# Half of an image's mix moved from the convolution stage of the next image to the first projection of the image after it, and the masks of both tap halves applied by one operation

## The edit

For images 1 to 6, the convolution stage of image n mixes only the first 16 chunks of image n-1, one for each eight channels, with two slots of `xr` in place of four. The other 16 chunks are mixed in the first projection of image n+1, one for each two of its chunks, in the two `yst` buffers; GpSimd issues their loads and stores, and waits for a store to land before it loads the buffer again. Image 7's convolution still mixes all of image 6, and image 7's own mix stays at the end of the kernel. The block's output is written into the output tensor itself, which replaces the internal tensor. The second part of the tap sums is loaded at the end of the first projection, into another buffer. In the convolution, the high and low halves of the taps lie side by side, so that the three masking operations take both halves (4608 or 896 elements a partition) in place of one (2304 or 448).

```diff
+LATE = NCH // 2
...
+            def half_step(n, j, q, first, more):
+                sp.wait_ge(x_used, n * XQ + j * 2 + (NCH + CX + 1 + q))
+                sp.sem_inc(passed["sp"], 1)
+                sp.dma_start(image(n - 1, j * 2 + q), xr[q]).then_inc(out_done[q], 16)
+                if q == 0 and not first:
+                    load_half(n, j, 1, True)
+                if q == 1 and more:
+                    load_half(n, j + 1, 0, True)
+                if more:
+                    load_enhanced_half(j + 1, q)
...
# GpSimd
+            def late_load(n, k):
+                if k >= 2:
+                    pool.wait_ge(late_out[k % 2], (n - 2) * YL + 16 * (k // 2))
+                    pool.sem_inc(passed["pool"], 1)
+                pool.dma_start(yst[k % 2], image(n - 2, LATE + k)).then_inc(y_in[k % 2], 16)
+                px = slice((LATE + k) * CHUNK, (LATE + k + 1) * CHUNK)
+                pool.dma_start(enh_late[k % 2][0:2 * M, :], e_flat[:, px]).then_inc(el_in[k % 2], 16)
+                pool.dma_start(enh_late[k % 2][2 * M:3 * M, :], e_flat[0:M, px]).then_inc(el_in[k % 2], 16)
+
+            def late_store(n, k):
+                pool.wait_ge(late_done, (n - 2) * LATE + (k + 2))
+                pool.sem_inc(passed["pool"], 1)
+                pool.dma_start(image(n - 2, LATE + k), yst[k % 2]).then_inc(late_out[k % 2], 16)
+
+            def phase_a(n):
...
+                for k in range(2):
+                    late_load(n, k)
+                for k in range(LATE):
+                    late_store(n, k)
+                    if k + 2 < LATE:
+                        late_load(n, k + 2)
...
# VectorE
+            def late_mix(n, k):
+
+                dve.wait_ge(late_ready, (n - 2) * LATE + (k + 1))
+                dve.wait_ge(y_in[k % 2], (n - 2) * YL + 16 * (k // 2 + 1))
+                dve.sem_inc(passed["dve"], 1)
+                for h in range(KH):
+                    ins = V.tensor_tensor(yst[k % 2][:, h, :], ps[6 + h][:, :], yst[k % 2][:, h, :], ALU.add)
+                ins.then_inc(late_done, 1)
...
                     chunk(n, c // 8, c % 8, more=c < NCH - 2)
+                    if late and c % 2:
+                        late_mix(n, c // 2)
...
-                V.tensor_tensor(vlo, v_at, vhi[i], ALU.subtract).then_inc(v_low, 1)
-
-            def place(i, h, v):
-
-                V.tensor_tensor(toep[i][:, h, :, 0:T1].rearrange("p c (e f) -> p c e f", e=3),
-                                v.unsqueeze(2).to_broadcast([P, VCH, 3, VEL]),
-                                k["mask1"][:].unsqueeze(1).to_broadcast([P, VCH, 3, VEL]), ALU.mult)
+                V.tensor_tensor(vlo[i], v_at, vhi[i], ALU.subtract).then_inc(v_low, 1)
+
+            def place(i):
+
+                table = toep[i].rearrange("p h c f -> p (h c) f")
+                V.tensor_tensor(table[:, :, 0:T1].rearrange("p k (e f) -> p k e f", e=3),
+                                vhl[i].unsqueeze(2).to_broadcast([P, 2 * VCH, 3, VEL]),
+                                k["mask1"][:].unsqueeze(1).to_broadcast([P, 2 * VCH, 3, VEL]), ALU.mult)
...
# TensorE
+            def late_mix(n, k):
+
+                pe.wait_ge(el_in[k % 2], (n - 2) * EL + 32 * (k // 2 + 1))
+                pe.wait_ge(late_done, (n - 2) * LATE + (k + 1))
+                pe.sem_inc(passed["pe"], 1)
+                for h in range(KH):
+                    mm = T.matmul(ps[6 + h][:, :], wol[:, h * P:(h + 1) * P], enh_late[k % 2], start=True, stop=True)
+                mm.then_inc(late_ready, 1)
...
                         chunk(n, c // 8, c % 8)
+                        if late and c % 2:
+                            late_mix(n, c // 2)
...
-                        if mix and c % 4 == 2:
+                        if mix == FULL_MIX and c % 4 == 2:
                             mix_group(n, jj * 2 + i, c // 4)
+                        if mix == HALF_MIX and c % 8 == 6:
+                            half_group(n, jj * 2 + i, c // 8)
```

More of the change, by code:

```diff
@@ L22 @@
 GST = 8
+LATE = NCH // 2
+NO_MIX, HALF_MIX, FULL_MIX = range(3)
 PAD = 3
@@ L57 @@
 HB = 2 * NOH
-WORK5 = 2 * 16 * NBINS
+WORK5 = 2 * 16 * NBINS + 384
 PW_SCALE = 64.0
@@ L151, in build @@
         wtap = work5[:, 0:TAPS]
-        vlo = work5[:, TAPS:TAPS + VCH * VEL].rearrange("p (c f) -> p c f", c=VCH)
-        assert TAPS + VCH * VEL <= pwm_at
-        vhi = [work3[:, 2 * G + i * VCH * VEL:2 * G + (i + 1) * VCH * VEL].rearrange("p (c f) -> p c f", c=VCH) for i in range(2)]
+        assert TAPS + 2 * VCH * VEL <= pwm_at
+        both = [work3[:, 2 * G:2 * G + 2 * VCH * VEL], work5[:, TAPS:TAPS + 2 * VCH * VEL]]
+        vhl = [v.rearrange("p (k f) -> p k f", k=2 * VCH) for v in both]
+        vhi, vlo = ([v[:, h * VCH:(h + 1) * VCH, :] for v in vhl] for h in range(2))
         assert 2 * G + 2 * VCH * VEL <= t3
@@ L160, in build @@
         enh_hl = work4[:, :].rearrange("p (t m x) -> p t m x", t=2, m=M)
+        enh2 = sb("enh2", [3 * M, 2 * CHUNK], F16)
+        enh_late = [enh2[:, i * CHUNK:(i + 1) * CHUNK] for i in range(2)]
         enh_in = [work4[0:3 * M, 2 * i * CHUNK:2 * (i + 1) * CHUNK] for i in range(2)]
@@ L170, in build @@
         gst += [yst2[:, i * OUT3:(i + 1) * OUT3] for i in range(4)]
-        tap_sum = [spare[:, 0:TAPS0], yst2[:, 0:TAPS - TAPS0]]
+        tap_sum = [spare[:, 0:TAPS0], xr2[0].rearrange("p h x -> p (h x)")[:, 0:TAPS - TAPS0]]
         pwT = spare[:, TAPS0:TAPS0 + 3 * C].rearrange("p (q c) -> p q c", q=3)
@@ L246, in build @@
         mix_ready = sem("mix_ready")
+        late_ready, late_done = sem("late_ready"), sem("late_done")
+        y_in, el_in = [sem(f"y_in{i}") for i in range(2)], [sem(f"el_in{i}") for i in range(2)]
+        late_out = [sem(f"late_out{i}") for i in range(2)]
         passed = {e: sem("passed_" + e) for e in ("sp", "pool", "act", "dve", "pe")}
@@ L254, in build @@
         GI, OI = 16 * P // GST, 16 * NCH // XSLOTS
+        YL, EL = 16 * LATE // 2, 32 * LATE // 2
         J4 = NCH // 4
@@ L277, in build, with image @@
         left_right = [picked(ps[u][:, :], 0, (PERIOD, GROUPS), (VEL + 4, 2), (1, 4)) for u in range(CR)]
+        e_flat = e_dram.rearrange("m y x -> m (y x)")
+        def image(n, c):
+            return out_d[bass.ds(n, 1), :, :, bass.ds(c * CHUNK, CHUNK)].rearrange("n h p x -> p (n h) x")
         def conv_groups(ap):
@@ L301, in phase_a @@
                 if onehots:
[L302 to L309, removed]
+                    for s in range(4):
+                        load_x(n, 0, 0, s)
+                        if s < 2:
+                            load_onehot(n, s)
+                    for c in range(4, NCH):
                         load_x(n, 0, c // 4, c % 4)
-                        if c % 2 == 0 and c < HB:
+                        if c % 2 == 0 and c // 2 < NOH:
                             load_onehot(n, c // 2)
-                with sp.Fori((HB + 2) // 4 if onehots else 0, J4) as j:
-                    for s in range(4):
-                        load_x(n, 0, j, s)
+                else:
+                    with sp.Fori(0, J4) as j:
+                        for s in range(4):
+                            load_x(n, 0, j, s)
                 sp.wait_ge(hb_ready, n * NCH + (NCH + CX))
@@ L320, in phase_a @@
                 sp.dma_start(tap_sum[0], t["taps"][:, 0:TAPS0]).then_inc(taps_in, 16)
+                sp.dma_start(tap_sum[1], t["taps"][:, TAPS0:TAPS]).then_inc(taps_in, 16)
                 sp.dma_start(pwT, t["pwT"]).then_inc(taps_in, 16)
@@ L340, in load_y @@
                 sp.sem_inc(passed["sp"], 1)
-                sp.dma_start(xr[s], y_dram[:, :, bass.ds((j * 4 + s) * CHUNK, CHUNK)].rearrange("h p x -> p h x"))\
-                    .then_inc(x_in[s], 16)
+                sp.dma_start(xr[s], image(n - 1, j * 4 + s)).then_inc(x_in[s], 16)
             def store_out(n, j, s):
@@ L347, in store_out, with store_enhanced @@
                 sp.sem_inc(passed["sp"], 1)
-                sp.dma_start(out_d[bass.ds(n - 1, 1), :, :, bass.ds((j * 4 + s) * CHUNK, CHUNK)]
-                             .rearrange("n h p x -> p (n h) x"), xr[s]).then_inc(out_done[s], 16)
-            def start_mix(n, gated):
+                sp.dma_start(image(n - 1, j * 4 + s), xr[s]).then_inc(out_done[s], 16)
+            def store_enhanced(n, late):
+                if late:
+                    sp.wait_ge(late_done, (n - 2) * LATE + (LATE + 1))
+                    sp.sem_inc(passed["sp"], 1)
                 for i in range(2):
@@ L354, in start_mix @@
                     sp.sem_inc(passed["sp"], 1)
-                for s in range(2):
-                    load_y(n, 0, s, False)
                 sp.wait_ge(l_dve, (n - 1) * LD + LD)
@@ L363, in start_mix @@
                 sp.sem_inc(passed["sp"], 1)
+            def start_mix(n, gated):
+                store_enhanced(n, gated)
                 for i in range(2):
@@ L368, in start_mix, with load_half, load_enhanced_half, start_half @@
                     sp.sem_inc(passed["sp"], 1)
```

(179 more changed lines are left out.)

3 lines of the change are left out of this document (1 added, 2 removed).

## What the kernel has to compute

```python
def layer0(x, ...):                     # 8 images, 256 channels, 128 x 128
    h = einsum('bchw,oc->bohw', x, pw1_w) + pw1_b          # first projection
    scores = sigmoid(relu(h.mean((2, 3)) @ fc1_w.T + fc1_b) @ fc2_w.T + fc2_b)
    ...                                 # mask of the 128 best scores, offsets from relu(h)
    sel = (relu(h) * mask)[:, :128]
    for ksz, base in ((3, dw3), (5, dw5), (7, dw7)):
        w = base[:128] * (1 + scale) + shift               # taps of each image
        outs.append(depthwise_conv(sel, w))
    return einsum('bchw,oc->bohw', concat(outs), pw_w[:, :384]) + pw_b + x
def layer1(x, w_in, w_out):
    x_proj = einsum('bchw,mc->bmhw', x, w_in)              # 16 maps
    f = fftshift(fft2(x_proj)); ...     # histogram of angles, two peaks, gain map
    x_enh = ifft2(ifftshift(f * gain)).real
    return x + einsum('bmhw,cm->bchw', x_enh, w_out)       # "the mix"
return layer1(layer0(x))
```

## Baseline

| | us |
|---|---|
| median of 3 runs | 4521.46 |
| lowest, highest | 4520.09, 4528.42 |
| the profiled execution, its own time | 4521.71 |
| its span in the trace | 4519.9 |

### Profiler output for the unedited kernel

The page is one execution under the profiler, slowest core; times in us unless marked ns, Lnnn a source line. Parts: engine busy times, 40 slices in busy tenths (PEclk is TensorE's granted clock), DMA queues, the critical chain, the costliest instruction groups (busy, mean ns, idle before and its releaser), DMA issues.

```text
span 4519.9 us, 105047 instructions
## 1 busy us (share of the span) xinstructions
PE 3794.8 (84%) x31008; PEld 2497.6 (55%) x31008; DVE 3274.9 (72%) x5949; ACT 2788.0 (62%) x4521; POOL 1538.9 (34%) x1416
## 2 busy tenths in 40 slices
PE   7799979799797987879979889797897888887962
PEld 4684557545575455754567445673466735566440
DVE  5785679766796767966679567895679955797653
ACT  5677656575575755756657566566656666665730
POOL 1336213371143702446024450335403262132610
PEclk9899999999898999999989999899998999999975
DMA  5369739995499944999459984699847997389949
GB/s 163 114 192 375 252 107 312 327 392 192 124 325 329 384 167 146 328 340 353 162 175 336 352 325 143 208 341 354 294 136 235 334 368 261 119 283 325 380 142 305
DMA packets 736261, 1186.40 MB, mean 262 GB/s; under 512 B 120574, under 2 KB 386223, under 8 KB 735952
## 3 DMA queue, kind: packets, MB, share of 16 engines
q1 hardware_dynamic: 686800, 1144.60, 73.3%
q0 software_dynamic: 49152, 37.87, 3.8%
HBM read 666.27 MB, written 478.15 MB: 253 GB/s over the span
## 4 chain that ended last, share of the span: by engine, by line
PE 29%; issue 26%; POOL 14%; DVE 14%; SPq 7%; DMA 5%; ACT 3%; POOLq 0%; DVEq 0%; ACTq 0%
POOL work L537 13%; PE ps L1322 8%; PE ps L1234 5%; SPq L386 3%; PE ps L1218 3%; DVE work L922 2%; DVE work L773 2%; DMA work<-conv_out 2%; PE ps L1223 2%; PE ps L1241 2%; DMA out<-xr 2%; PE ps L1377 1%; DVE work L927 1%; PE ps L1230 1%; POOL ends L518 1%
## 5 line engine op out<-in xcount | busy, mean ns | idle before, releaser
L1322 PE MATMUL ps<-work,arena 128*128 128x384 f16 x3072 | 1045.2, 340 | 118.7 <-DVE work L927 54.6
L502 POOL DMA_DIRECT2D ends<-arena x384 | 210.2, 550 | 2027.0 <-DVE arena L782 1191.7
L1377 PE MATMUL ps<-work,pwh 128*128 128x512 f16 x3072 | 735.7, 383 | 183.2 <-issue 124.5
L1322 PE MATMUL ps<-work,side 128*128 128x224 f16 x3072 | 805.8, 262 | 2.7 <-ACT side L599 1.3
L1322 PE MATMUL ps<-work,ends 128*128 128x192 f16 x3072 | 763.7, 249 | 0.0
L978 DVE SCALAR_TENSOR_TENSOR yst<-ps,xr 128x512 f32<-128x512 f32 x512 | 329.9, 686 | 547.5 <-PE ps L1377 287.4
L922 DVE TENSOR_TENSOR work<-work,k_mask 128x2304 f16<-128x2304 f16 x512 | 691.8, 1351 | 5.8 <-PE ps L1322 2.0
L1377 PEld LDWEIGHTS ps<-work,pwh 128*128 128x128 f16 x3072 | 284.6, 98 | 607.2 <-issue 305.4
L537 POOL TENSOR_TENSOR work<-arena,work 128x1536 f16<-128x1536 f32 x128 | 425.9, 3329 | 547.1 <-ACT work L648 547.1
L1322 PEld LDWEIGHTS ps<-work,arena 128*128 (+1 forms) x3072 | 442.3, 144 | 254.5 <-issue 229.5
L537 POOL TENSOR_TENSOR work<-work 128x1536 f16<-128x1536 f32 x128 | 433.4, 3386 | 169.4 <-ACT work L648 169.4
(11 more groups left out here) (202 smaller groups left out, 6631.6 us busy)
## 6 DMA issues: line engine op xcount, KB each, us to landing
xr<-in_x SPq DMA_DIRECT2D x512, 512.0 KB, 7.6
block_out<-yst SPq DMA_DIRECT2D x256, 512.0 KB, 6.6
xr<-block_out SPq DMA_DIRECT2D x256, 512.0 KB, 6.0
out<-xr SPq DMA_DIRECT2D x256, 512.0 KB, 5.1
conv_out<-work SPq DMA_DIRECT2D x512, 192.0 KB, 4.8
conv_out<-yst SPq DMA_DIRECT2D x512, 192.0 KB, 4.7
work<-conv_out SPq DMA_DIRECT2D x64, 1536.0 KB, 9.8
arena<-conv_out SPq DMA_DIRECT2D x56, 1536.0 KB, 9.5
```

Source lines behind the costliest of these rows:

```text
L1322: return T.matmul(out, lhs, rhs, start=start, stop=stop, skip_group_check=True)
L1377: mm = T.matmul(ps[2 * g + h][:, :], w[:, q, h * P:(h + 1) * P], parts[d][:, 2 - q if g else q], start=(i == 0 and q == 0), stop=(i == 2 a ...
```

## A guess before measuring

VectorE bounds the convolution before the change, TensorE after it. Gains of 150 us (images 1 to 6) and some 10 (image 7), 160 together, less 80 in first projections, gave 4441 us, range 4385 to 4525 in 8 of 10 cases.

## Timing with the edit

New time over old: 1.0288, so slower.

| | us |
|---|---|
| before, median (4 runs, 4520.09 to 4529.77) | 4524.94 |
| after, median (4 runs, 4643.68 to 4659.78) | 4657.04 |
| ratio after to before, with 95% interval | 1.0288 (1.0268 to 1.0307) |
| the profiled execution after: its own time, its span | 4656.62, 4655.1 |

The change makes the kernel 132 us slower. The stages of the two traces, from the first matmul of a stage to its last one, tell where. "First projection" ends with the last sum of activations; the means are over the images that the change touches.

The account below looks back on a forecast made before the run.

Parts of the forecast that it names:

- both big terms: Images 1 to 6: convolution gains about 25 us each, 150 in all; first projections of images 2 to 7 cost about 80.
- What bounds the convolution before the change: Convolution: VectorE sets the pace, busy 188.4 of 194 us while TensorE has 173.7; 5.9 us for each four channels.
- 10 us for the masks alone: Convolution of image 7: gains some 10 us by the merged masking operations alone.
- The convolution's gain, 25 us an image for images 1 to 6: Convolution, images 1 to 6: 32 groups times 0.8 us saved, about 25 us each, 150 in all.
- TensorE would take over: Convolution: VectorE would need about 4.95 us a group and TensorE 5.1, so TensorE would set the pace.
- The cost in the first projection, 13 us an image: First projection, images 2 to 7: 32 additions (22 us) and 32 matmuls (7 us) partly hide, costing 13 us each, about 80.
- The way to slower: First projection: GpSimd's store-landing waits and loads make 11 us a chunk pair, stage 176 us, kernel near 4630; slower: chance 0.17.

## Review

### Why the prediction was wrong

It forecast 4441 us, within 4385 to 4525; measured were 4657.04. It had the sign of both big terms and the size of neither, and with that the sign of their sum wrong.

- **What bounds the convolution before the change: right, but not all of it.** VectorE is busy for 188.4 of the 194 us around image 4's convolution. The transfers are as full: the DMA share is 0.99. Image 7 shows what that means. It keeps the whole mix in its convolution and has only the merged masks; VectorE's busy time fell from 183.7 to 177.8 us, and the stage only from 188.6 to 187.9, at a DMA share of 1.00. The prediction gave it 10 us for the masks alone. That the DMA engines held it there is argued from this share and from TensorE's wait for loads of the enhanced maps, which rose from 0.9 to 9.4 us; no run took transfers away from that stage.
- **The convolution's gain, 25 us an image for images 1 to 6: VectorE's relief came, the gain did not.** VectorE's busy time in image 4's convolution fell by 24.6 us (183.7 to 159.1), but the stages became only 8.6 us shorter on average (190.2 to 181.6). The step that failed is that TensorE would take over: VectorE went on holding the stage, now by waiting for loads of block output (11.3 us in a convolution of 183). The prediction read the change from four slots of `xr` to two as bookkeeping; it cut the time between issue of a load and its use to one addition. With four slots in the changed kernel, and the same work, the convolution took 168.7 us, a gain of 21.5, and TensorE and VectorE shared the pace (159.2 and 159.5 us busy).
- **The cost in the first projection, 13 us an image: this step failed and decided the outcome.** It was 33.0 us (128.2 to 161.2), 198 us over six images, and turned a gain into a loss. The term counted the added work and put no wait for the transfers into the sum. For work it was about right: with GpSimd's loads and stores of the moved chunks left out, and all their matmuls and additions kept, the stage took 137.5 us, 9.3 more than before.
- **The main cause is the loop through two buffers, with the work inside it.** A buffer goes from an addition through its store (5.73 us to land in the turn traced), GpSimd's issues, the next load (5.53 us until the maps have landed) and the matmuls to the next addition, and TensorE and VectorE wait for it in the middle of their chunks. The transfers with the compute left out gave a stage of 141.1 us, the compute with the transfers left out 137.5, both 161.2; that the parts add up because the additions and matmuls lie between the two landings is read from the trace. With four buffers in place of two, and each load waiting for an older store, the same work and the same bytes took 138.3 us, and the kernel 4520.87 us, level with before. GpSimd's waiting in order kept the other buffer's stores back little: the 16 stores of image 4 were issued 0.7 to 2.8 us after their additions, 1.1 on average.
- **A part of the 33.0 us is TensorE at a lower clock.** On average over the six images, 9.7 us are the busy time of the added work, 16.7 are more idle time, and 6.6 are the same 1158 matmuls taking longer (138.8 us busy, against 132.2 with the transfers left out), at a granted clock of 0.91 to 0.96 instead of 0.97 to 1.00. The prediction had no term for it.
- **The way to slower was named, with a chance of 0.17.** This was GpSimd's round trip of store, load and wait; the prediction put 11 us on a pair of chunks and 4630 us on the kernel for it, and measured were 10.1 us (161.2 by 16) and 4657.04. The error was in its weight. In the trace before, a like store took 5.1 us to land and a like load 6.0, so of the 16.0 us that two pairs of chunks leave for a turn of a buffer, 11.1 us were landings before any issue, matmul, addition or wait in order. That sum was not made.

The Trainium skill, in DMA: Bandwidth & Descriptors, section "Anatomy of one DMA — SWDGE (gpsimd) path", puts a transfer at a constant 2.0 us, mostly the receipt of the last write, plus its bytes at 436 GB/s; that is an estimate of 3.2 us for 512 KB. The fastest of GpSimd's stores in image 4's first projection after the change took 3.2 us, in agreement, but their median was 5.7 and the slowest took 8.6; here the measurement decides.

### What to carry to other kernels

Work moved into a stage with idle bandwidth has to be priced as a loop: add the landings, issues and engine steps that one buffer passes in a turn, divide by the number of buffers, and compare that with the time of the step that waits for it. Here a turn took 20.4 us on average in image 4, through two buffers, where the step had been 8.0 us; two more buffers took 22.9 of the 33.0 us of cost away, and what stayed was about the work. When a change reduces the number of slots, look where the load is issued and where its data are wanted: with a lead of one addition VectorE waited 11.3 us in a convolution for loads that took 5.7 us to land in the median, with a lead of three it waited for none. And when an engine is relieved in a stage where the DMA share reads 0.99, ask first what the transfers leave to be gained.

### What the runs showed of the hardware

Costs that hide singly need not hide together: 9.3 us for the moved work by itself and 12.9 for its transfers by themselves were 33.0 in one loop. The granted clock of TensorE followed its waits: 0.98 in image 4's first projection before, 0.91 after, with 23 us idle, and 0.98 again with four buffers. After the change, TensorE's four longest waits for the enhanced maps in that stage lasted 4.0 to 5.9 us, and in the 5 to 6 us behind each of them the granted clock was 0.50 to 0.72, that is, at the lower of its two levels (1.2 and 2.4 GHz) for more than half of the time or all of it. GpSimd spends 0.76 us to issue a store of 512 KB and 0.51 us for a load of 16 KB: 32 times the bytes took half as long again to issue. The small load took 4.6 us to land in the median all the same. It was issued 1.25 us behind a load of 512 KB, and in all 14 turns of image 4 it landed 0.3 to 0.5 us after that one; the opposite order was not run.
